# Split words loaded behind later rows instead of ahead of the first rows, and waited for on TensorE

## The chip, the cores and the metric

The kernel runs on one core of a Trainium2 chip. The metric is the device time of one execution in microseconds (us), lower is better. Three runs of the kernel before gave 651.44, 649.25 and 651.31 us, median 651.31 us. Everything read from the inside comes from one execution recorded by the hardware profiler.

Names of engines: TensorE (PE, matrix products; its weight loads are PEld), VectorE (DVE), ScalarE (ACT), GpSimd (POOL) and SyncE (SP, which here only issues DMAs).

## The reference, cut to what matters

One transformer layer on 2 x 1024 tokens of width 256: modulated layer norm, causal attention with 16 heads, a gated residual, a second modulated layer norm, and a mixture of experts with a shared expert. The change lies in the mixture of experts.

```python
cw = _combine_weights(xt, gate_w)              # 4 of 16 experts per token
for e in range(E):
    a = _swiglu(xt @ expert_up_w[e].T)         # 256 -> 2 x 176 -> 176
    out = out + cw[:, e:e + 1] * (a @ expert_down_w[e].T)
out = out + _swiglu(xt @ shared_up_w.T) @ shared_down_w.T
```

## The kernel before, in words

The kernel has three parts in time: attention (with the layer norms and the routing worked in between), the shared expert (20 steps, until about 450 us), and the routed experts in blocks of 128 rows (from about 454 us to 620 us), followed by the gathering of the four outputs of each token.

**Blocks.** Every token's normalised row is written to the stretch of each of its four experts in `chosen_rows` in DRAM (`send_rows`, an indirect DMA from GpSimd, L1167). The stretches are then worked off in NB = 79 blocks of 128 rows, experts in rising order, every expert with at least one block. For block b: SyncE loads its rows into one of four buffers G (`load_block(b)`, L977, 132 KB); TensorE turns them (`turn_unit(b)`, L2369); ScalarE rounds them (xh, L1418) and VectorE takes the rest (xl, L1931), then finds the places that the results go to (ytmp L1938, YIX L1942); TensorE multiplies with the expert's up words (`up_unit(b)`, L2415, six products); the gate is applied (sg, act_a, ah, al); TensorE turns that (`turn_act`, L2427) and multiplies with the down words (`down_unit`, L2439 to L2444); ScalarE copies the result (Y, L1439) and GpSimd scatters it (L1233).

TensorE's order within step s is: `up_unit(s)`, `turn_act(s-1)`, `turn_unit(s+2)`, `down_unit(s-2)`. `turn_unit(b)` needs the rows of block b landed and xl of block b-1 made, since there is one PSUM bank for turned rows. SyncE issues the load of block b >= 4 when block b-4 was turned and its places are found (`t1_ps`, `yix_step`); SyncE works its list strictly in order, and all its DMAs go through one queue.

**Words.** The weights of an expert ("words") are kept as a high and a low part, 1088 KB together. Items 0 and 1 are the shared expert's halves, item 2 + e is expert e. Items 2 to 10 are loaded raw (608 KB each) and split on ScalarE and VectorE during the shared expert. Items 11 to 17 (experts 9 to 15) were split by GpSimd during attention and stored to DRAM; `load_final(k)` (L887) brings item k back as a whole, 1088 KB, through SyncE's queue, once its place in SBUF is free (`place_free`). These seven are the split words of which the change speaks. Block b belongs to an expert of at most b, so blocks up to 8 cannot need any of the seven.

**Where SyncE issues what.** The table `POST_SP` says what SyncE does after each step of the shared expert, and `BLOCK_SP` what it does behind the load of a block's rows. Before, items 11 and 12 stand ahead of block 0's rows, 13 and 14 behind block 3's, 15, 16 and 17 behind those of 5, 6 and 8; and SyncE waits for item b+2 before it issues the rows of block b, for b = 9 to 15.

**The seam.** At the end of the shared expert TensorE does the last down products of chunk 3 (`s_down_tiles(3, 0)` and `(3, 1)`, six products each, L2335), four products that serve only to keep it busy (`idle_products`, L2381), and `turn_unit(0)`. Before, `turn_unit(0)` stands between the two groups of six. On VectorE the two last pairs of `s_add` (L1923 and L1927) stand on either side of `turn_low(0)`, which makes xl of block 0.

Of the kernel before, what the change touches and what calls it, by code (L numbers as in the profile page):

```python
# [48 lines left out]
NSH = 2  # L49
# [6 lines left out]
NW = NSH + NE  # L56
# [61 lines left out]
def interleave():  # L118
# [74 lines left out]
PRE = NSH + 9  # L193
# [5 lines left out]
WORDS_OUT, WORDS_IN = LOW_MADE + 48, LOW_MADE + 48 + 16  # L199
# [40 lines left out]
EARLY_LOADS = {6: (3, 4, 5), 7: (6,)}  # L240
POST_SP = {
    -1: [("store", 2), ("load", 7)], 2: [("turned", 2)], 6: [("store", 3)], 7: [("turned", 3)], 9: [("load", 8), ("load", 9)],
    11: [("pads", 0, 16)], 12: [("load", 10), ("final", 11), ("final", 12)],
}

LAST_OUT = 5
# [45 lines left out]
SN = len(S_ORDER)  # L292
# [10 lines left out]
assert all(PLACE[NSH + e] == NSH + e + sum(d for first, d in PLACE_STEPS if e >= first) for e in range(NE))  # L303
BLOCK_DVE = {1: [("lo", 10)]}

BLOCK_SP = {3: [("final", 13), ("final", 14)], 5: [("final", 15)], 6: [("final", 16)], 8: [("final", 17)]}
for _table, _lead in ((BLOCK_DVE, 5), (BLOCK_SP, 3)):
    assert all(_s <= _p[1] - _lead for _s in _table for _p in _table[_s])

# [20 lines left out]
def program(nc, x, wqk, bqk, wv, bv, wout, bout, cT, wmod, wgate, wsh, wexp, qkd, modrows, hTd, xd, padd, zd, wd, out):  # L330
    with ExitStack() as ctx:

        def sem(name):
            return ctx.enter_context(nc.semaphore(name))
# [273 lines left out]
        w_raw = [sem(f"landed{i}") for i in range(NW)]  # L608
# [5 lines left out]
        pads = sem("pads")  # L614
# [148 lines left out]
        def _(sp):  # L763
# [188 lines left out]
            def load_block(b):  # L952
                if b == 0:
                    sp.wait_ge(tab_ready, 1)
                if b % SP_LOAD == 0:
                    n = min(SP_LOAD, NB - b)
                    _, values = nc.values_load_multi_w_load_instructions(
                        rbt[0:1, b:b + n], engines=(mybir.EngineType.SP,), min_val=0, max_val=XROWS // P - 1,
                        skip_runtime_bounds_check_because="a block lies in its expert's stretch or behind all of them")
                    where.update({b + k: v for k, v in enumerate(values)})  # L960
                if b == 0:
                    for c in range(NC):
                        sp.wait_ge(xs_out[c], 16 * TPC * TOPK)
                    sp.wait_ge(pad_out, 16 * NE)

                    for k in range(PRE, NW):
                        sp.wait_ge(w_raw[k], WORDS_OUT)
                if b >= GRING:

                    sp.wait_ge(t1_ps, b - GRING + 1)  # L970
                    sp.wait_ge(yix_step, 2 * (b - GRING) + 2)


                sp.wait_ge(w_lo, NSH + min(b, PRE - NSH - 1) + 1)
                if PRE <= b + NSH < NW:
                    sp.wait_ge(w_raw[b + NSH], WORDS_IN)
                sp.dma_start(G[b % GRING][:, :], xd.rearrange("(n p) w -> n p w", p=P)[bass.ds(where[b], 1)].rearrange(  # L977
                    "a p w -> p (a w)")).then_inc(g_in[b % GRING], 16)

            def work(piece):  # L980
                if piece[0] == "store":
                    store_turned(piece[1])
                if piece[0] == "turned":
                    load_turned(piece[1])
                if piece[0] == "pads":
                    pad_experts(sp, mybir.EngineType.SP, piece[1], piece[2])
                if piece[0] == "load":
                    load_words(piece[1])
                if piece[0] == "final":
                    load_final(piece[1])  # L990
# [4 lines left out]
            for b in range(NB):  # L995
                load_block(b)
                for piece in BLOCK_SP.get(b, ()):
                    work(piece)
# [476 lines left out]
        def _(dve):  # L1475
# [98 lines left out]
            for c in range(NC):  # L1574
# [15 lines left out]
                for v in range(2):  # L1590
# [6 lines left out]
                    b, kt = c // (S // CH), (c % (S // CH)) * TPC + 2 * v  # L1597
# [238 lines left out]
            def work(piece):  # L1836
                what = piece[0]
                if what == "res":
                    residual(piece[1], piece[2])
                if what == "stats":  # L1840
                    statistics(piece[1], piece[2])
                if what == "aggr":
                    averages(piece[1], piece[2])
                if what == "rows":
                    make_rows(piece[1], piece[2])
                if what == "soft":
                    soften(piece[1])
                if what == "ta":
                    copy_out(piece[1], piece[2])
                if what == "route":  # L1850
                    route(piece[1], piece[2], piece[3])
                if what == "norm":
                    normalise(piece[1])
                if what == "tot":
                    totals()
                if what == "tab":
                    block_tables()
                if what == "lo":
                    low_words(dve, nc.vector, piece[1])
                if what == "xl":  # L1860
                    rows_low(piece[1])
# [39 lines left out]
            def s_multiply(c, f):  # L1901
                i, n = FC * c + f, FEATS[f]
                dve.wait_ge(s_silu, i + 1)
                if i >= 2:
                    dve.wait_ge(s_low, i - 1)
                nc.vector.tensor_tensor(s_act[i % 2][0:n, :], s_up[i % 2][1][0:n, :], s_gate[i % 2][0:n, :],
                                        ALU.mult).then_inc(s_mult, 1)

            def s_rest(c, f):
                i, n = FC * c + f, FEATS[f]  # L1910
                dve.wait_ge(s_high, i + 1)
                nc.vector.tensor_tensor(s_al[i % AHR][0:n, :], s_act[i % 2][0:n, :], s_ah[i % AHR][0:n, :].bitcast(F32),
                                        ALU.subtract).then_inc(s_low, 1)
# [15 lines left out]
            def turn_low(u):  # L1929
                dve.wait_ge(xh_done, u + 1)  # L1930
                nc.vector.tensor_tensor(xl[u % 2][:, :], xbank[:, 0:H], xh[u % 2][:, :].bitcast(F32),  # L1931
                                        ALU.subtract).then_inc(xl_done, 1)
                find_outputs(u)
# [10 lines left out]
            for s in range(-1, SN):  # L1944
                if s >= 0 and S_ORDER[s][0] == "u":
                    s_multiply(*S_ORDER[s][1:])
                for piece in POST_DVE.get(s, ()):
                    work(piece)
                if s >= 0 and S_ORDER[s][0] == "u":
                    s_rest(*S_ORDER[s][1:])  # L1950
                if s >= 0 and S_ORDER[s][0] == "d" and not any(s in late for late in LATE_SUMS.values()):
                    s_add(*S_ORDER[s][1:])
                for d in LATE_SUMS.get(s, ()):
                    s_add(*S_ORDER[d][1:])
                for piece in POST_DVE.get(s + 0.5, ()):
                    work(piece)
                if s == SN - 2:

                    turn_low(0)

# [59 lines left out]
        def _(pe):  # L2020
# [362 lines left out]
            for s in range(-1, SN):  # L2383
                if s >= 0:
                    (s_multiply if S_ORDER[s][0] == "u" else s_down_tiles)(*S_ORDER[s][1:])
                if s in IDLE_PE:
                    idle_products(s)
                for piece in POST_PE.get(s, ()):
                    work(piece)
                if s == SN - 2:  # L2390
                    turn_unit(0)

            expert = {}
# [4 lines left out]

            def up_unit(u):
                pe.wait_ge(xl_done, u + 1)  # L2400
                if u >= 2:
                    pe.wait_ge(a_done, u - 1)

                if u % IDX_LOAD == 0:
                    if u == 0:
                        pe.wait_ge(tab_ready, TAB_STEPS)
                    n = min(IDX_LOAD, NB - u)
                    _, values = nc.values_load_multi_w_load_instructions(
                        ebt[0:1, u:u + n], engines=(mybir.EngineType.PE,), min_val=0, max_val=NE - 1,
                        skip_runtime_bounds_check_because="the table's entries are counts, clamped on VectorE to "  # L2410
                        "the last expert")
                    expert.update({u + k: v for k, v in enumerate(values)})
                for k in range(KH):
                    for n, (x_part, first) in enumerate(((xh, 0), (xh, HIW), (xl, 0))):
                        ins = nc.tensor.matmul(ubank[u % 2][:, 0:2 * EI], x_part[u % 2][:, k * P:(k + 1) * P],  # L2415
                                               words(u, first + k * 2 * EI, 2 * EI), start=(k == 0 and n == 0),
                                               stop=(k == KH - 1 and n == 2))
                ins.then_inc(u_ps, 1)
# [109 lines left out]
```

## Time and profile before

| what | value |
|---|---|
| median of 3 runs | 651.31 us (649.25 to 651.44) |
| span of the profiled execution, first to last instruction | 644.6 us |
| TensorE busy | 582.1 us, 90% of the span |
| VectorE, ScalarE, GpSimd busy | 76%, 59%, 52% |
| mean granted TensorE clock | 0.976 |
| bytes moved by DMA | 113.62 MB, 176 GB/s over the span |
| chain of work that ended last, TensorE's share | 24% |

The total time of the profiled execution itself is not given beside its span; the median of the runs is 6.7 us above the span, and that difference is the start and the end of the program, which lie outside the recorded instructions. Times in the text are microseconds from the start of the span. A clock of 1.00 is 2.4 GHz, 0.50 is 1.2 GHz. The DMA share is the mean busy share of the core's 16 DMA engines.

### The profile page before, as it was taken

Reading aid. Unit: us, or ns where it says so; the run is one execution under the profiler, and the core shown is the slowest. Engines: PE = TensorE matmul, PEld = TensorE weight load, DVE = VectorE, ACT = ScalarE, POOL = GpSimd, SP = SyncE. Lnnn points to the kernel's source line nnn. Section 1 sums busy time; section 2 is a strip of 40 time slices with the busy share of each in tenths; the row PEclk is TensorE's granted clock in tenths of the full one; section 3 lists DMA queues with packets and bytes.
Section 4 is the critical chain, followed back from the end, with each engine's and each line's share of the span. In section 5 each row is a group of like instructions: output and inputs, shape, how many; then the busy total and the mean of one; then the engine's idle time right before and its main releaser. Section 6 shows DMA issues by size and latency. Waiting matters only on the chain. (4 is left out here: it accounts for less than half of the span.)

```text
span 644.6 us, 13664 instructions
## 1 busy us (share of the span) xinstructions
PE 582.1 (90%) x3960; PEld 395.7 (61%) x3960; DVE 487.5 (76%) x1415; ACT 382.8 (59%) x926; POOL 337.9 (52%) x585
## 2 busy tenths in 40 slices
PE   3879879999999999998997799997799999999996
PEld 3657533434343444444342378776799999999985
DVE  4888978888888868776967568898566766666648
ACT  3546437666766656655858552643356777776662
POOL 5524614455747527763738876774144444444430
PEclk9989969999999999998999989999799999999999
DMA  8349965961707273451305243665964444444498
GB/s 270 137 158 288 334 221 151 243 210 71 216 26 224 87 209 141 136 185 63 118 34 174 77 150 115 232 217 207 364 220 134 135 135 134 133 135 134 126 374 335
DMA packets 69066, 113.62 MB, mean 176 GB/s; under 512 B 12578, under 2 KB 51106, under 8 KB 67844
## 3 DMA queue, kind: packets, MB, share of 16 engines
q1 hardware_dynamic: 62036, 93.74, 45.3%
q0 software_dynamic: 6864, 19.01, 7.6%
q8 instruction: 34, 0.56, 0.4%
q14 instruction: 36, 0.29, 0.1%
q10 hardware_dynamic: 96, 0.01, 0.0%
HBM read 60.57 MB, written 49.94 MB: 171 GB/s over the span
## 5 line engine op out<-in xcount | busy, mean ns | idle before, releaser
L1377 ACT ACTIVATE Pr<-bank 128x512 f32<-128x512 f32 (+3 forms) x384 | 165.5, 494 | 94.8 <-PE bank L2166 91.1
L1517 DVE TENSOR_REDUCE mxA<-bank 128x1 f32<-128x128 f32 (+3 forms) x256 | 112.2, 484 | 23.9 <-PE bank L2062 23.7
L1233 POOL DMA_INDIRECT expert_rows<-Y,YIX x79 | 75.7, 959 | 104.0 <-DVE ytmp L1938 75.5
L2166 PE MATMUL bank<-Qs,Ks 99*128 99x512 bf16 (+3 forms) x384 | 118.6, 332 | 8.0 <-ACT Pr L1377 3.8
L2062 PE MATMUL bank<-Ks,Qs 96*128 96x512 bf16 (+3 forms) x384 | 122.1, 334 | 2.2 <-DVE mxA L1517 1.3
L1517 DVE TENSOR_REDUCE mxB<-bank 128x1 f32<-128x512 f32 x128 | 81.5, 681 | 13.5 <-PE bank L2062 13.4
L2152 PE MATMUL bank<-Pr,Vst 128*32 128x512 f32 (+3 forms) x768 | 83.4, 507 | 4.4 <-POOL Pr L1217 4.4
L1167 POOL DMA_INDIRECT chosen_rows<-Hx,pos x64 | 69.9, 1093 | 21.1 <-issue 17.5
L2415 PE MATMUL bank<-W,xh 128*128 x316 | 78.3, 329 | 0.4 <-issue 0.4
L1215 POOL TENSOR_TENSOR tick<-ident 128x1 f32<-128x1 f32 x128 | 25.4, 198 | 100.5 <-ACT Pr L1377 99.7
L2166 PEld LDWEIGHTS bank<-Qs,Ks 99*128 99x128 bf16 x384 | 36.0, 98 | 61.4 <-ACT Pr L1377 38.7
L2060 PE MATMUL bank<-mask,identb 128*128 128x128 bf16 x256 | 55.1, 227 | 7.7 <-DVE mxA L1517 5.3
L1968 DVE TENSOR_TENSOR act_a<-bank,sg 128x176 f32<-128x176 f32 x79 | 27.0, 342 | 45.3 <-ACT sg L1424 45.2
L2062 PEld LDWEIGHTS bank<-Ks,Qs 96*128 96x128 bf16 x384 | 38.1, 99 | 28.8 <-DVE mxA L1517 6.1
L1217 POOL TENSOR_SCALAR_AFFINE_SELECT Pr<-Pr 128x256 f32<-128x256 f32 x128 | 53.3, 416 | 0.0
L2415 PEld LDWEIGHTS bank<-W,xh 128*128 128x128 f32 x316 | 52.3, 189 | 1.3 <-issue 1.0
L2415 PE MATMUL bank<-W,xl 128*128 x158 | 51.3, 325 | 0.0
L1424 ACT ACTIVATE sg<-bank 128x176 f32<-128x176 f32 x79 | 25.1, 317 | 37.4 <-PE bank L2415 37.4
L2060 PEld LDWEIGHTS bank<-mask,identb 128*128 128x128 bf16 x256 | 25.1, 98 | 30.0 <-DVE mxA L1517 13.6
L1439 ACT ACTIVATE Y<-bank 128x256 f32<-128x256 f32 x79 | 30.3, 384 | 13.7 <-PE bank L2444 5.4
L1931 DVE TENSOR_TENSOR xl<-bank,xh 128x256 fp32r<-128x256 f32 x79 | 32.9, 416 | 5.8 <-ACT xh L1418 5.8
L2369 PE MATMUL bank<-ident,G 128*128 128x128 f32 x158 | 30.9, 278 | 6.0 <-DMA G<-chosen_rows 6.0
(254 smaller groups left out, 1314.8 us busy)
## 6 DMA issues: line engine op xcount, KB each, us to landing
G<-chosen_rows SPq DMA_DIRECT2D x79, 132.0 KB
Z<-expert_rows SPq DMA_DIRECT2D x16, 512.0 KB, 12.3
W<-expert_words SPq DMA_DIRECT2D x7, 1088.0 KB, 7.1
qk_parts<-AP SPq DMA_DIRECT2D x16, 384.0 KB, 5.0
Qs<-qk_parts SPq DMA_DIRECT2D x16, 384.0 KB, 4.2
Ks<-qk_parts SPq DMA_DIRECT2D x8, 768.0 KB, 9.0
Wraw<-in_wexp SPq DMA_DIRECT2D x9, 608.0 KB, 5.1
SA<-in_wexp SPq DMA_DIRECT2D x7, 608.0 KB, 10.5
```

What stands on the lines that cost most here:

```text
L1167: nc.gpsimd.indirect_dma_start(out=xd, out_offset=bass.IndirectOffsetOnAxis(ap=pos[:, c * TPC + t, j:j + 1], axis=0), in_=chosen(c)[:, t, ...
L1217: nc.gpsimd.affine_select(out=v, in_=v, compare_op=ALU.is_ge, fill=0.0, base=0, pattern=[[0, 2], [1, P]], channel_multiplier=-1).then_inc( ...
L1233: nc.gpsimd.indirect_dma_start(out=zd, out_offset=bass.IndirectOffsetOnAxis(ap=YIX[:, b:b + 1], axis=0), in_=Y[b % YRING], in_offset=None) ...
L1377: nc.scalar.activation(Pr[(2 * s + j // 2) % 4][:, j % 2, 0:w], ebank[p % RING][:, 0:w], ACT.Exp, scale=SCALE).then_inc(exp_done, EXP)
L1517: nc.vector.tensor_reduce(dst, mbank[u % RING][:, 0:w], AX.X, ALU.max).then_inc(m_red, 1)
L1931: nc.vector.tensor_tensor(xl[u % 2][:, :], xbank[:, 0:H], xh[u % 2][:, :].bitcast(F32), ALU.subtract).then_inc(xl_done, 1)
L2060: nc.tensor.matmul(mbank[u % RING][:, w - P:w], identb[:, :], mask[:, :], start=True, stop=False, skip_group_check=True)
L2062: nc.tensor.matmul(mbank[u % RING][:, 0:w], Qs[slot][0:NPR, i // TPC, j, (i % TPC) * P:(i % TPC + 1) * P], Ks[slot][0:NPR, j, k0:k0 + w], ...
L2152: ins = nc.tensor.matmul(pvb[32 * j:32 * j + 32, q0:CH], Vst[slot][:, kt, 32 * j:32 * j + 32], Pr[(2 * s + j // 2) % 4][:, j % 2, 0:w], st ...
L2166: nc.tensor.matmul(ebank[p % RING][:, 0:CH - q0], Ks[slot][0:NAUG, j, kt * P:(kt + 1) * P], Qs[slot][0:NAUG, qc, j, q0:CH], start=True, st ...
L2369: ins = nc.tensor.transpose(xbank[:, k * P:(k + 1) * P], G[u % GRING][:, k * P:(k + 1) * P], ident[:, :])
L2415: ins = nc.tensor.matmul(ubank[u % 2][:, 0:2 * EI], x_part[u % 2][:, k * P:(k + 1) * P], words(u, first + k * 2 * EI, 2 * EI), start=(k == ...
```

## The change

The seven loads of split words move to later places on SyncE: items 11 to 17 now stand behind the rows of blocks 4, 6, 8, 9, 11, 12 and 14. SyncE no longer waits for their landing; TensorE waits for item u+2 ahead of the up products of block u, u = 9 to 15. And `turn_unit(0)` on TensorE and `turn_low(0)` on VectorE move behind the last step of the shared expert.

```diff
 POST_SP = {
...
-    11: [("pads", 0, 16)], 12: [("load", 10), ("final", 11), ("final", 12)],
+    11: [("pads", 0, 16)], 12: [("load", 10)],
 }
...
-BLOCK_SP = {3: [("final", 13), ("final", 14)], 5: [("final", 15)], 6: [("final", 16)], 8: [("final", 17)]}
+BLOCK_SP = {4: [("final", 11)], 6: [("final", 12)], 8: [("final", 13)], 9: [("final", 14)], 11: [("final", 15)], 12: [("final", 16)],
+            14: [("final", 17)]}
...
                 sp.wait_ge(w_lo, NSH + min(b, PRE - NSH - 1) + 1)
-                if PRE <= b + NSH < NW:
-                    sp.wait_ge(w_raw[b + NSH], WORDS_IN)
...
-                if s == SN - 2:
+                if s == SN - 1:
 
                     turn_low(0)
...
-                if s == SN - 2:
+                if s == SN - 1:
                     turn_unit(0)
...
             def up_unit(u):
                 pe.wait_ge(xl_done, u + 1)
+                if PRE <= u + NSH < NW:
+                    pe.wait_ge(w_raw[u + NSH], WORDS_IN)
```

The new lines shift the numbers, so the same row load is L977 before and L976 now, a load of split words L887 and L888.

First place: SyncE ahead of the first block's rows (Wraw7 is the last raw load, W the split words, the TENSOR_LOAD reads four block numbers, an ISA row is a wait, G0 is the first of four row buffers). Before:

```order
L864 DMA Wraw7_125<-in_wexp 128x1216
L887 DMA W_117<-expert_words 128x2176 x2
L957 TENSOR_LOAD rbt_78
L977 ISA
L977 DMA G0_167<-chosen_rows 128x264
```

Now:

```order
L865 DMA Wraw7_125<-in_wexp 128x1216
L958 TENSOR_LOAD rbt_78
L976 ISA
L976 DMA G0_167<-chosen_rows 128x264
L976 ISA
```

The two loads of words that stood ahead of the first row load are gone from there.

Second place: SyncE behind the rows of block 3 (G0, G1 and G2 are now the buffers of blocks 4, 5 and 6). Before:

```order
L887 DMA W_117<-expert_words 128x2176 x2
L957 TENSOR_LOAD rbt_78
L977 ISA
L977 DMA G0_167<-chosen_rows 128x264
L977 ISA
L977 DMA G1_168<-chosen_rows 128x264
L887 DMA W_117<-expert_words 128x2176
```

Now:

```order
L976 DMA G3_170<-chosen_rows 128x264
L958 TENSOR_LOAD rbt_78
L976 ISA
L976 DMA G0_167<-chosen_rows 128x264
L888 DMA W_117<-expert_words 128x2176
L976 ISA
L976 DMA G1_168<-chosen_rows 128x264
L976 ISA
L976 DMA G2_169<-chosen_rows 128x264
L888 DMA W_117<-expert_words 128x2176
```

The two loads ahead of block 4's rows are gone too; one load stands behind the rows of block 4 and one behind those of block 6.

Third place: TensorE at the seam (the products into bank7 are the last group of the shared expert, those into bank0 the four that keep it busy, those into bank3 turn the rows of blocks 0 and 1). Before:

```order
L2335 MATMUL bank6<-W_117,s_al1_149 128x256
L2369 MATMUL bank3<-ident_53,G0_167 128x128 x2
L2335 MATMUL bank7<-W_117,s_ah1_148 128x256 x2
L2335 MATMUL bank7<-W_117,s_al1_149 128x256
L2335 MATMUL bank7<-W_117,s_ah1_148 128x256 x2
L2335 MATMUL bank7<-W_117,s_al1_149 128x256
L2381 MATMUL bank0<-W_117 128x512 x4
L2369 MATMUL bank3<-ident_53,G1_168 128x128 x2
L2408 TENSOR_LOAD ebt_77
```

Now:

```order
L2334 MATMUL bank6<-W_117,s_al1_149 128x256
L2334 MATMUL bank7<-W_117,s_ah1_148 128x256 x2
L2334 MATMUL bank7<-W_117,s_al1_149 128x256
L2334 MATMUL bank7<-W_117,s_ah1_148 128x256 x2
L2334 MATMUL bank7<-W_117,s_al1_149 128x256
L2380 MATMUL bank0<-W_117 128x512 x4
L2368 MATMUL bank3<-ident_53,G0_167 128x128 x2
L2368 MATMUL bank3<-ident_53,G1_168 128x128 x2
L2409 TENSOR_LOAD ebt_77
```

The turn of block 0's rows stood ahead of the last group; it stands behind the four products now, right ahead of the turn of block 1, which waits for xl of block 0 (`xl_done`). VectorE's order moves alike: xl, ytmp and YIX of block 0 stand behind the last pair of additions instead of ahead of it. On ScalarE and GpSimd no instruction moves.

## Rows read from the trace of the kernel before

**Rows 1.** Page, part 2: granted TensorE clock in 40 slices of the span.

```profile
PEclk9989969999999999998999989999799999999999
```

**Rows 2.** Chain of work that ended last: start us, length us, what.

```profile
445.67 0.02 SPq L849
...
447.56 6.25 DMA G<-chosen_rows
...
462.38 7.57 DMA G<-chosen_rows
```

**Rows 3.** Waits of TensorE, 445 to 480: us in total, times, longest.

```profile
PE bank L2369 <- DMA G<-chosen_rows: 6.0, 3, 4.7
```

**Rows 4.** Timeline, SyncE and TensorE: start, length, instruction [idle before <-releaser].

```profile
445.81 0.83 SPq L887 DMA_DIRECT2D W<-expert_words  x2
...
447.56 1.92 SPq L977 DMA_DIRECT2D G<-chosen_rows  x4
...
448.13 0.50 PE L2335 MATMUL bank<-W,s_ah 96*128 96x256 f32 x2 [1.02 <-DVE s_al L1912]
...
448.83 0.28 PE L2335 MATMUL bank<-W,s_al 96*128 96x256 f32 x1
...
453.85 0.69 PE L2369 MATMUL bank<-ident,G 128*128 128x128 f32 x2 [4.75 <-DMA G<-chosen_rows]
...
457.32 0.63 PE L2369 MATMUL bank<-ident,G 128*128 128x128 f32 x2
```

**Rows 5.** Timeline of VectorE, 448 to 456.

```profile
449.40 0.68 DVE L1923 TENSOR_TENSOR Y<-bank,GBr 128x512 f32<-128x512 f32 x1
...
450.12 0.69 DVE L1927 TENSOR_TENSOR X<-X,Y 128x512 f32<-128x512 f32 x1
...
454.99 0.42 DVE L1931 TENSOR_TENSOR xl<-bank,xh 128x256 fp32r<-128x256 f32 x1 [4.18 <-ACT xh L1418]
...
455.58 0.16 DVE L1942 TENSOR_REDUCE YIX<-ytmp 128x1 uint32<-128x4 f32 x1
```

**Rows 6.** Timeline of TensorE: ten warming products at the full clock.

```profile
429.99 2.43 PE L2381 MATMUL bank<-W 128*128 128x512 f32 x10
```

**Rows 7.** Stretches: PE, PEld, DVE, ACT, POOL busy; clock, DMA share, GB/s.

```profile
453.85:458.35 4.50, 4.50 (x17) 4.00 (x18) 2.10 (x5) 0.74 (x2) 0.00 (x0) 0.50 0.93 351
...
301.34:304.37 3.03, 3.03 (x14) 0.62 (x13) 2.40 (x9) 0.98 (x2) 0.55 (x2) 0.50 0.03 5
...
446.90:474.10 27.20, 20.14 (x123) 18.14 (x123) 17.12 (x56) 11.02 (x32) 4.18 (x5) 0.87 0.96 363
...
450.00:457.00 7.00, 3.15 (x12) 2.86 (x13) 2.59 (x7) 0.38 (x1) 0.00 (x0) 0.61 1.01 397
```

**Rows 8.** DMA queues, 500 to 600: packets, MB, time as share.

```profile
q1 hardware_dynamic: 7147, 6.71, 27.0%
...
q0 software_dynamic: 2400, 6.56, 16.4%
```

**Rows 9.** DMA issues, 445 to 480: KB each, median us to landing.

```profile
W<-expert_words SPq DMA_DIRECT2D x7, 1088.0 KB, 7.1
```

**Rows 10.** Timeline, TensorE's turns of rows and one SyncE row load.

```profile
462.85 0.44 PE L2369 MATMUL bank<-ident,G 128*128 128x128 f32 x2 [0.70 <-DMA G<-chosen_rows]
...
469.99 0.44 PE L2369 MATMUL bank<-ident,G 128*128 128x128 f32 x2 [0.58 <-DMA G<-chosen_rows]
...
472.10 0.38 PE L2369 MATMUL bank<-ident,G 128*128 128x128 f32 x2
...
474.06 0.33 SPq L977 DMA_DIRECT2D G<-chosen_rows  x1
...
484.66 0.38 PE L2369 MATMUL bank<-ident,G 128*128 128x128 f32 x2
...
486.67 0.38 PE L2369 MATMUL bank<-ident,G 128*128 128x128 f32 x2
```

**Rows 11.** Timeline of TensorE behind an earlier idle stretch.

```profile
300.88 0.23 PE L2060 MATMUL bank<-mask,identb 128*128 128x128 bf16 x1 [1.63 <-DVE mxA L1517]
```

## The prediction, made before the changed kernel ran

> **What bounds the kernel now.** I first read the clock line of the page [rows 1]: TensorE is granted nearly its full clock everywhere; the lowest of the late slices, a 7, is the 29th, some 16 us from 451 on. That is the seam between the shared expert and the blocks. The chain of waits is next, and there the reader is to see what the seam hangs on: the last scattered rows have landed at 445.67, SyncE issues block 0's rows at 447.56, and the chain then stands 6.25 us on that load; a later row load holds it for 7.57 us [rows 2]. TensorE's waits for 445 to 480 say the same: 6.0 us in three waits for rows, the longest 4.7 [rows 3]. The timeline shows why a 132 KB load takes so long: two loads of split words were issued at 445.81, ahead of it on the same queue [rows 4]. TensorE ends a group of six products at 449.11, stands until 453.85, and runs at 1.2 GHz until 458.35 [rows 4, 7]. Behind the seam two more turns of rows wait 0.70 and 0.58 us [rows 10]; from there the turns follow each other every 2.01 us (484.66, 486.67), bound by TensorE alone [rows 10]. Whatever the turn of block 15 (486.67) gains or loses is therefore gained or lost at the end, since blocks 16 to 78 and all behind them are unchanged. I do the sum at that turn. It is made against the span of 644.6 us; the median of the runs lies 6.7 us higher, and I carry that difference over unchanged.
>
> **Part 1, no words ahead of the first rows.** Item 11's place asked for the rows that landed at 445.67, and so does the first row load. What SyncE needs from the end of the two word issues (446.64) to block 0's issue is 0.92 us [rows 4], with the reading of block numbers in it, which now lies ahead of the landing. I put block 0's issue at 446.5, 1.1 us earlier. The DMA engines start about 1.1 us behind an issue (445.81, busy from 446.9), the rows are 0.54 us of data (below) and land 1.0 us later at least: 449.1. At the worst, 6.25 us as now, it is 452.75. I take 449.1, since nothing stands ahead any more.
>
> **Part 2, the turn of block 0 moved behind the last products.** TensorE goes on from 449.11 with the last six products (0.98 us as the group before, 448.13 to 449.11 [rows 4]) and the four that keep it busy, 2.43 / 10 x 4 = 0.97 us at full clock [rows 6]: 450.8 with the overlap of neighbours. So block 0's rows have 1.7 us of slack. The moved step has a price on VectorE: xl of block 0 stands behind two more additions now. They start where the last pair ends, 450.81 [rows 5], take 0.7 us each, and xl (0.42 us) is done at 452.7. The turn of block 1 waits for it, so TensorE stands from 451.05 to 452.75, a new wait of 1.7 us, with all of block 0 queued behind. The turn of block 1 comes at 452.75 instead of 457.32: 4.6 us won. Half a microsecond more comes from block 0's products, which ran their first 0.8 us at half clock [rows 7], and the two later waits that this queue caused, 0.70 and 0.58 us, would go too: 6.4 us in all, if nothing new were late. Block 15 would turn at 480.3.
>
> **Part 3, the words behind later rows.** The seven loads are the same, 1088 KB each [rows 9]; they start later. Before, the queue ran from 446.9 to 474.1 almost without a gap: share 0.96, 363 GB/s [rows 7]. In it are seven words, the rows of blocks 0 to 11 (that of block 12 is issued at 474.06 [rows 10]) and the scatters of five blocks. The price of a row load comes from the steady stretch, where 100 us hold 50 blocks: 27.0 us of the engines' time for the rows' queue and 16.4 us for the scatters' [rows 8], 0.54 and 0.33 us a block. A word is bounded from both sides: from the sum, (27.2 x 0.96 - 12 x 0.54 - 5 x 0.33) / 7 = 2.57 us; from the rate of a stretch that is nearly all words, 1.114 MB at 397 GB/s [rows 7], 2.81 us. I take 2.7. By this a load's landing lies behind the queue's end of its data: block 0, 446.9 + 2 x 2.7 + 0.54 = 452.8 against 453.81, 1.0 us; block 4 (four words and five rows ahead and with it), 460.4 against 462.8, 2.4 us; block 7 (six words, eight rows, two scatters), 468.1 against 469.95, 1.85 us [rows 4, 10]. I take 1.75.
>
> Now the queue starts over when block 4's rows are issued. That load waits for the places of block 0, which are found 0.75 us behind the start of its xl (454.99 to 455.74 [rows 5]), so at 453.0; issue at 453.2, the engines busy from 454.3. Each later row load follows the turn four blocks earlier by 1.96 us (472.10 to 474.06 [rows 10]), so a row load leads its own turn by about 6 us, three steps. A step's rows and scatter need 0.87 us of the engines, a word 2.7, and a step lasts 2.01 us: seven words within ten blocks are 27.6 us of transfer in 20 us. The queue must fall behind, and the rows stand in it behind the words. Block 10 (four words, seven rows, five scatters): 454.3 + 10.8 + 3.8 + 1.65 + 1.75 = 472.3, wanted at 470.3: 2.0 us of waits at the turns of blocks 9 and 10 together. Block 13 (six words, ten rows, eight scatters): 480.3, wanted at 476.3 + 2.0: another 2.0. Block 15 (seven words, twelve rows, nine scatters): 454.3 + 18.9 + 6.5 + 3.0 + 1.75 = 484.45, wanted at 484.3. It turns at 484.5 against 486.67 before: **2.2 us won**, and 4.2 of the 6.4 us given back. With 2.57 and a lag of 1.0 it is 482.8 (3.9 won), with 2.81 and 2.4 it is 485.9 (0.8 won).
>
> A rate lower than these is to be weighed: over the whole burst the queue moved 363 GB/s, over the words alone 397 [rows 7]. The Trainium skill, "DMA: Bandwidth & Descriptors", section Specifications, puts the limit of the memory at about 358 GB/s for each core. By that a word would be an estimated 3.1 us and block 15 would turn at 487.3. The trace disagrees with its 397 GB/s; the rule has its chance among the rivals.
>
> **Part 4, the waits moved from SyncE to TensorE.** Seven waits go from SyncE and seven come on TensorE. A word is issued behind the rows of a block that is five (item 11) to one (item 17) ahead of the first block that may need it. Item 17 stands ahead of block 15's rows in the queue, so it has landed when these have, at 484.45, and block 15's products come two steps, 4 us, behind the turn. So the waits cost nothing, cover 4 us; without that cover, what the word is late, with the turn and the down products of older blocks queued behind it. A wait that is passed is between nothing and the 0.02 us of a SyncE check in the chain [rows 2], at most 0.2 us for seven. On SyncE nothing is won by dropping them: the words had landed by then.
>
> **Rivals.**
> - *The queue is no bound.* Then all 6.4 us stay: 644.9. For it: engines' shares and landings are spread by 1.4 us in my three landings, and a row load that shares the engines with a word may finish earlier than a strict queue lets it. Against it: block 7's rows were 7.57 us under way behind words [rows 2].
> - *Words do not explain the seam.* If block 0's rows take 6.25 us whatever stands ahead, they land at 452.75, the turn of block 1 comes at about 453.8, 1.05 us later than planned, and the queue with it: 1.1 won, 650.2. Against it: the landings fit the sum.
> - *The slow queue.* If words move at the burst's 363 GB/s [rows 7], 1.114 MB take 3.1 us each, and block 15 turns at 454.3 + 21.7 + 9.5 + 1.75 = 487.3, 0.6 later than before: 651.9. The rule of the Trainium skill on the memory's limit, named in part 3, points this way.
> - *The clock, slower than before.* An idle stretch of 1.63 us at 300.88 [rows 11] was followed by 3.03 us at 1.2 GHz, 301.34 to 304.37 [rows 7], which costs 1.5 us of work; the 1.02 us at 448.13 [rows 4] was not followed by a fall. My new waits, 1.7 us at the seam and up to 2.0 at the turns of blocks 10 and 13, are of the first kind. A fall at the seam or behind block 10 only eats the next wait for rows. Falls behind block 13's and 15's waits have none to eat: two cost 3.0 us. It decides from 2.2 us on; with the slow end of the queue (0.8 won) it gives 653.5.
>
> **How the numbers follow.** Forecast 0.50, queue no bound 0.21, words not the cause 0.06, slow queue 0.12, clock 0.11. The likeliest is 651.3 - 2.2 = **649.1 us**, a span of 642.4; its own range is 647.4 to 650.5. The range of 644.6 to 652.6 reaches to the free queue on one side and past the slow queue on the other, and leaves out most of the clock's case and the tails. About 0.5% (3.3 us) is what a measurement of this kernel can tell from no change. Faster by more than that: nearly all of the free queue and the tail of the forecast, 0.29. Slower by more: a good half of the clock's case, 0.07. Within: 0.64.
>
> **What would show it.** Right: block 0's rows issued near 446.5 and no TensorE wait for them; a wait of about 1.7 us for VectorE's xl ahead of the turn of block 1 near 452.75; DMA share near 1.0 from 455 to 483; TensorE waits for rows at the turns of blocks 9 to 13, one to two us each and some 4 in all; block 15's turn near 484.5; no wait for words. Wrong: the turn of block 15 near 480 with no waits for rows (the queue is no bound), a TensorE wait for W ahead of the up products, the clock at 0.50 behind block 13, or a first landing still six us behind its issue.

## The result and the profile after

| | kernel before | kernel after |
|---|---|---|
| median of 20 runs, us | 651.38 | 648.78 |
| ratio, 95% interval | | 0.9967 (0.9952 to 0.9983) |
| span of the profiled execution | 644.6 | 646.8 |
| mean granted clock of it | 0.976 | 0.976 |

The kernel became 2.6 us faster by the medians, 2.1 us by the ratio; 649.1 was predicted. The profiled execution of after took 648.59 us, so only 1.8 us lie around its span (1.7 to 3.0 us in every execution whose span is on record). The 6.7 us that I put around the span of before were therefore mostly the distance between a quick execution and the median. The two spans must not be subtracted: the trace of after is already 3.8 us late at the seam, in code that the change doesn't touch. By the seam I mean from here on a point that both traces show, the start of the last group but one of shared products (448.13 in [rows 4], 451.90 in after), and I compare both from there.

The page's clock line of after, which answers to [rows 1]; the 29th slice is a 7 no longer:

```profile
PEclk9989959999999999998999979999999999999999
```

TensorE's waits of after, 452 to 490 (us in total, times, longest), which answer to [rows 3]:

```profile
PE bank L2368 <- DMA G<-chosen_rows: 2.9, 3, 1.2
PE bank L2368 <- DVE xl L1930: 1.6, 1, 1.6
...
PE bank L2416 <- issue: 0.6, 2, 0.4
PE bank L2428 <- DVE al L1975: 0.3, 1, 0.3
```

The wait of 4.7 us is gone, the predicted wait for xl is there, and three short waits for rows stand later. None is for a word. The timeline of after, which answers to [rows 4, 10] (start, length, instruction, idle time before it and its releaser), shows where:

```profile
449.76 7.34 SPq L976 DMA_DIRECT2D G<-chosen_rows  x5
...
451.90 0.50 PE L2334 MATMUL bank<-W,s_ah 96*128 96x256 f32 x2 [1.01 <-DVE s_al L1911]
...
454.36 0.38 PE L2368 MATMUL bank<-ident,G 128*128 128x128 f32 x2
...
456.38 0.41 PE L2368 MATMUL bank<-ident,G 128*128 128x128 f32 x2 [1.64 <-DVE xl L1930]
...
474.05 0.44 PE L2368 MATMUL bank<-ident,G 128*128 128x128 f32 x2 [1.21 <-DMA G<-chosen_rows]
...
477.64 0.44 PE L2368 MATMUL bank<-ident,G 128*128 128x128 f32 x2 [0.96 <-DMA G<-chosen_rows]
...
479.75 0.38 PE L2368 MATMUL bank<-ident,G 128*128 128x128 f32 x2
...
484.65 0.44 PE L2368 MATMUL bank<-ident,G 128*128 128x128 f32 x2 [0.72 <-DMA G<-chosen_rows]
...
489.05 0.38 PE L2368 MATMUL bank<-ident,G 128*128 128x128 f32 x2
```

Block 0's rows no longer hold TensorE (454.36, no wait). The waits for rows are those of blocks 9, 10 and 13. From the seam to the turn of block 15 it is 37.15 us, against 38.54 before (448.13 to 486.67): 1.4 us won in these two executions. The chain of waits, [rows 2] before, now runs through two later row loads:

```profile
455.90 0.34 DVE xl L1930
456.38 0.41 PE bank L2368 x2
...
465.85 8.15 DMA G<-chosen_rows
...
475.89 8.71 DMA G<-chosen_rows
```

A load of 132 KB is still 8 us under way behind the words, only at another place. The stretches (busy time of the engines, clock, DMA share, GB/s), against [rows 7]:

```profile
457.50:486.00 28.50, 25.02 (x169) 22.59 (x169) 18.93 (x79) 14.46 (x45) 8.62 (x9) 1.00 0.99 366
...
454.00:457.00 3.00, 1.15 (x7) 0.56 (x5) 2.48 (x6) 0.56 (x2) 0.00 (x0) 1.00 0.00 0
...
474.00:478.00 4.00, 2.90 (x18) 2.41 (x19) 1.50 (x6) 1.37 (x4) 0.96 (x1) 1.00 1.03 414
```

The DMA engines are full from 457.5 to 486, after some 4 us in which they move nothing at all (share 0.00 from 453.5 to 457.5, of which 3 us are shown). I take this idle time to be the price of the new places; e5 bears on it. The clock stays at 1.00 (2.4 GHz) through the seam, where before it fell to 0.50.

### The profile page after: what moved, and what is told of

It is laid out like the page before. It is cut to its first block and busy times, and to the rows that moved or that the text cites. A ratio compares the mean times of both kernels' runs of the same rounds, so it can differ in the third digit from the quotient of the medians.

```text
span 646.8 us, 13657 instructions
## 1 busy us (share of the span) xinstructions
PE 585.1 (90%) x3960; PEld 395.6 (61%) x3960; DVE 488.4 (75%) x1415; ACT 383.2 (59%) x926; POOL 339.1 (52%) x585
## 5 line engine op out<-in xcount | busy, mean ns | idle before, releaser
L2323 PE MATMUL bank<-XH,W 128*128 128x512 f32 (+1 forms) x96 | 33.1, 409 | 1.6 <-DVE s_act L1905 1.3
```

The lines of the kernel that those rows point to most:

```text
L2323: ins = nc.tensor.matmul(s_up[i % 2][g][0:n, :], Wsh[:, w:w + n], x_c, start=(k == 0 and m == 0), stop=(k == KH - 1 and m == 2))
```

## The experiments

My theory: the words cost what the 16 DMA engines' time costs between the first rows and the rows of block 15, and the two waits taken away at the seam come back in part behind blocks 9 to 13. Rivals: the words cost by their place in SyncE's queue; the moved turn alone makes the gain. All ratios are to the kernel before on the same chip, with their 95% interval; the last column is the turn of block 15 behind the seam in the one traced execution.

| run | ratio | interval | block 15 |
|---|---|---|---|
| before | | | 38.54 |
| after | 0.9967 | 0.9952 to 0.9983 | 37.15 |
| after again | 0.9964 | 0.9937 to 0.9991 | 36.88 |
| e1, turn back | 0.9955 | 0.9927 to 0.9983 | 36.03 |
| e2, turn alone | 1.0011 | 0.9987 to 1.0035 | 41.23 |
| e4, short words | 0.9909 | 0.9878 to 0.9939 | 32.69 |
| e5, two words early | 0.9916 | 0.9884 to 0.9949 | 35.45 |
| e6, two early, turn back | 0.9925 | 0.9894 to 0.9957 | 36.14 |
| e7, SyncE waits | 1.0072 | 1.0042 to 1.0101 | 43.53 |
| e8, other queue | 0.9971 | 0.9944 to 0.9998 | 37.60 |
| e9, three early | 0.9928 | 0.9902 to 0.9954 | 35.37 |
| e10, three early, turn back | 0.9962 | 0.9936 to 0.9988 | 35.46 |

One execution stands behind the last column, and it doesn't order runs that lie close (the clock at other places, for one, is not the same in each). The ratios decide. Two things can be read over all twelve traces. From the turn of block 15 to the end of the span they take 157.7 to 158.5 us (644.6 - 486.67 = 157.9 before, 646.8 - 489.05 = 157.8 after), so what block 15 gains behind the seam is indeed gained at the end. But the seam itself starts between 448.1 (before) and 455.6 (e5), and that scatter of single executions is larger than the change. The traces of e5 and e6 are the slowest executions of their runs (650.50 us against a median of 645.07, and 650.72 against 645.94), that of e1 the second slowest (650.81 against 647.24).

**The kernel after, once more.**

> The changed kernel once more, for a second trace on the chip of these runs: ratio 0.995 to 0.998, the turn of block 15 37 us behind the start of the last but one group of the shared expert's products, three waits for rows of 2.5 to 3.5 us together.

Measured 0.9964, row waits 2.3 us in three (a little under the range), xl 1.64: the same picture. At block 15 these two executions differ by 0.3 us.

**e1: the turn of block 0 back between the two last groups.**

```diff
-                if s == SN - 1:
+                if s == SN - 2:
                     turn_low(0)
...
-                if s == SN - 1:
+                if s == SN - 2:
                     turn_unit(0)
```

> The changed kernel with the turn of block 0 (TensorE) and its xl (VectorE) back ahead of the last step of the shared expert; the words stay behind the later rows. Theory (the rows' queue sets when block 15 turns, and the queue starts when block 0's places are found): xl of block 0 no longer stands behind two pairs of additions, the 1.6 us wait for it ahead of the turn of block 1 goes, block 4's rows are issued some 1.3 us earlier and everything behind them too: about 647.5 us, ratio to before 0.994 to 0.996, 1 to 1.5 us under the changed kernel (0.9967). Rival (the moved turn is what won the time): the gain goes, ratio 0.999 to 1.001. Second rival (only the waits for rows count and they stay): ratio 0.9965.

TensorE's waits of e1, 440 to 490:

```profile
PE bank L2368 <- DMA G<-chosen_rows: 2.8, 3, 1.2
...
PE bank L2368 <- DVE xl L1930: 0.3, 1, 0.3
```

Measured 0.9955, as the theory had it; the interval holds the ratio of after too, so by the runs alone it is not settled. The trace says that moving the turn costs the wait for xl, 1.64 instead of 0.31 us. With the words gone from ahead of the rows the old place of the turn is no worse.

**e2: the moved turn alone, on the kernel before.** (The edit is that of e1 the other way round.)

> The kernel before with only the turn of block 0 and its xl moved behind the last step of the shared expert; the words stay ahead of the rows. Theory: the last products and the four that keep TensorE busy run while block 0's rows are on their way, so the turn of block 1 comes about 2 us earlier, but the rows of blocks 4 and 7 still land behind the words at about the same time, so most is given back there: ratio 0.998 to 1.000. Rival (the moved turn is what won the time): ratio 0.9967 as the changed kernel.

The turns of blocks 0, 1 and 9 in e2, and a stretch behind the last of them:

```profile
456.67 0.69 PE L2369 MATMUL bank<-ident,G 128*128 128x128 f32 x2 [2.98 <-DMA G<-chosen_rows]
458.38 0.66 PE L2369 MATMUL bank<-ident,G 128*128 128x128 f32 x2 [1.02 <-DVE xl L1931]
...
478.26 0.44 PE L2369 MATMUL bank<-ident,G 128*128 128x128 f32 x2 [1.99 <-DMA G<-chosen_rows]
...
480.00:482.00 2.00, 2.00 (x9) 1.93 (x9) 0.00 (x0) 0.32 (x1) 0.96 (x1) 0.50 0.43 125
```

Measured 1.0011: nothing won, and the interval leaves out the rival's 0.9967. The wait for block 0's rows shrinks to 2.98 us, since TensorE comes later, but the rows land as late as ever, and the xl wait comes on top. With e1 it follows that the gain of the change doesn't come from the moved turn; it comes from the words' places, together with the waits that e7 looks at.

**e4: short words.** Each of the seven loads brings the first eighth of its columns, and experts 9 to 15 are computed with another expert's words; all instructions stay.

```diff
-    sp.dma_start(W[:, PLACE[k], :].bitcast(F32), wd[k - PRE])...
+    sp.dma_start(W[:, PLACE[k], 0:EW // 8].bitcast(F32), wd[k - PRE][:, 0:EW // 8])...
```

> The changed kernel in which each of the seven loads brings only the first eighth of a word's columns, and experts 9 to 15 are computed with the words of another expert: the transfer of the words is left out, everything else is as it was. Theory (the seven words hold up the rows of blocks 9, 10 and 13): TensorE's waits for rows at these turns, 2.9 us in the trace of the changed kernel, vanish, and what a drained TensorE loses behind them with the register loads: 645.0 to 646.0 us, ratio 0.990 to 0.992. Rival (these waits come from the rows' own late issue): 648.8 us, ratio 0.9967, the waits stay.

The waits of TensorE, 452 to 495, the loads of words, and the turn of block 15:

```profile
PE bank L2368 <- DVE xl L1930: 1.6, 1, 1.6
PE bank L2416 <- issue: 0.4, 1, 0.4
PE bank L2428 <- DVE al L1975: 0.3, 1, 0.3
...
W<-expert_words SPq DMA_DIRECT2D x7, 136.0 KB, 2.4
...
483.97 0.38 PE L2368 MATMUL bank<-ident,G 128*128 128x128 f32 x2
```

Measured 0.9909, no wait for rows. So seven eighths of the words' bytes hold 37.15 - 32.69 = 4.5 us between the seam and block 15 in the kernel after (4.2 against its second trace), where I had worked out 4.2 given back. Of the 4.5, 2.9 stand as waits for rows, and 1.0 in the steps behind the waits at blocks 9 and 13, which without any wait of their own last 0.62 and 0.40 us longer than a steady one (477.64 - 474.05 = 3.59 us to block 10, with 0.96 of wait, where a steady step has 2.01); behind the wait at block 10 it is only 0.10. I read this as TensorE's instruction queue running dry and filling again, which no run isolates. A sum made of waits alone misses it.

**e5: two words early.** Items 11 and 12 behind block 3's rows, into the idle time of the DMA engines, the others at every second block.

```diff
-BLOCK_SP = {4: [("final", 11)], 6: [("final", 12)], 8: [("final", 13)], 9: [("final", 14)], 11: [("final", 15)], 12: [("final", 16)],
-            14: [("final", 17)]}
+BLOCK_SP = {3: [("final", 11), ("final", 12)], 5: [("final", 13)], 7: [("final", 14)], 9: [("final", 15)], 11: [("final", 16)],
+            13: [("final", 17)]}
```

> The changed kernel with items 11 and 12 behind the rows of block 3 (where the DMA engines stood idle for 4 us), and items 13 to 17 behind the rows of blocks 5, 7, 9, 11 and 13. Theory (seven words in ten blocks are more than the queue can move, and the idle stretch ahead of them is lost transfer time): the queue ends about 4.5 us earlier, the waits for rows at blocks 9 to 13 vanish or shrink under 0.5 us each, block 4's rows are just in time: 645.5 to 646.5 us, ratio 0.991 to 0.993. Rival (any word close ahead of rows costs its landing): block 4's rows wait behind two words, 2 to 3 us are lost there and the time is 648 to 650 us, ratio 0.996 to 0.999.

TensorE's waits, 455 to 495, the stretch that was empty in after, and the two around the wait for block 12's rows:

```profile
PE bank L2368 <- DMA G<-chosen_rows: 2.0, 1, 2.0
PE bank L2368 <- DVE xl L1930: 1.6, 1, 1.6
...
458.00:462.00 4.00, 1.94 (x12) 1.43 (x11) 2.88 (x9) 0.77 (x2) 0.00 (x0) 1.00 1.01 413
...
482.00:486.00 4.00, 1.99 (x15) 1.73 (x15) 1.46 (x7) 1.06 (x4) 0.96 (x1) 1.00 1.02 403
486.00:490.00 4.00, 4.00 (x31) 3.96 (x31) 2.50 (x12) 2.59 (x8) 1.92 (x2) 1.00 0.48 170
```

Measured 0.9916, and its interval ends just below where that of after begins. Of the runs that keep the computation whole it has the lowest ratio, but e6 and e9 (0.9925 and 0.9928) can't be told from it. The waits at blocks 9, 10 and 13 went, as the theory had it; one of 2.0 us at block 12, where under 0.5 was expected, came in their place. The trace accounts for 37.15 - 35.45 = 1.7 us of the 3.3 us between the two ratios; where the rest lies I can't show from one execution. Nor does the run split the gain between the two early words and the new spacing of the other five.

**e6: both, e5's table and e1's turn.**

> Both edits that won alone: the turn of block 0 back ahead of the shared expert's last step, and items 11 and 12 behind the rows of block 3, 13 to 17 behind those of blocks 5, 7, 9, 11 and 13. Theory (two different losses, the wait for xl at the seam and the queue): the gains add, as far as the queue lets them: 0.9955 and 0.9916 against 0.9967 of the changed kernel give 0.990 to 0.991, 644.0 to 644.7 us on a before of 650.2 to 651. Rival (both only shift the same queue): ratio as with the second edit alone, 0.9916, or worse, since block 4's rows are asked for 1.3 us earlier behind the same two words.

Waits of e6, 440 to 495, and the stretch behind the wait:

```profile
PE bank L2368 <- DMA G<-chosen_rows: 2.7, 1, 2.7
...
PE bank L2368 <- DVE xl L1930: 0.3, 1, 0.3
...
482.00:486.00 4.00, 3.69 (x19) 3.67 (x20) 0.74 (x4) 1.15 (x4) 0.96 (x1) 0.61 0.48 166
```

Measured 0.9925, with an interval that holds both the sum of the gains (0.990 to 0.991) and e5's ratio: by the runs it is open whether they add. In the traced execution they don't. Of the 1.3 us won at the seam a part came back as a longer wait for block 12's rows (2.7 for 2.0), and behind that the granted clock was 0.61, so the next turn came 3.33 us later instead of 2.17. That is the fall that I had feared for after and that did not come there.

**e7: SyncE waits for the words, at the new places.**

```diff
                 sp.wait_ge(w_lo, NSH + min(b, PRE - NSH - 1) + 1)
+                if PRE <= b + NSH < NW:
+                    sp.wait_ge(w_raw[b + NSH], WORDS_IN)
...
                 pe.wait_ge(xl_done, u + 1)
-                if PRE <= u + NSH < NW:
-                    pe.wait_ge(w_raw[u + NSH], WORDS_IN)
```

> The changed kernel with the waits for the seven words given back to SyncE: ahead of the rows of block b, b = 9 to 15, instead of TensorE ahead of the up products of block b. Theory: a word is issued one to five blocks ahead and lands 8.2 us later (median of the changed kernel), so SyncE stands for items 14 to 17 and the rows of blocks 12 to 15 are issued late, block 15's some 5 us late; 1.5 to 5 us are lost: 650 to 654 us, ratio 1.000 to 1.005. Rival (it makes no difference which engine waits): ratio 0.9967.

SyncE's waits (450 to 495), TensorE's (440 to 495), and two stretches:

```profile
SPq L977 <- DMA W<-expert_words: 13.3, 4, 3.9
...
PE bank L2370 <- DMA G<-chosen_rows: 6.4, 5, 2.6
PE bank L2370 <- DVE xl L1932: 1.6, 1, 1.6
...
457.00:458.00 1.00, 1.00 (x5) 1.00 (x4) 0.16 (x1) 0.00 (x0) 0.00 (x0) 0.50 1.10 223
...
486.00:490.00 4.00, 2.83 (x12) 2.83 (x13) 0.71 (x3) 0.77 (x2) 0.38 (x1) 0.60 0.55 167
```

Measured 1.0072, slower than before and by more than either theory said. SyncE stands 13.3 us for words and issues the rows behind that late. In this execution the clock also fell to 0.50 right behind the wait for xl, of the same length as in after, which is a part of the 43.53. The edit that I priced at nothing decides the sign: at the new places SyncE's waits cost more than the change wins, and TensorE's in their stead cost nothing that the trace of after shows (no wait for W). At the old places SyncE's waits were free: from 440 to 500 the trace of before has none for a word. So I expect nothing from the moved waits alone; no run tests that.

**e8: the words on ScalarE's DMA queue**, issued by ScalarE at about the same times, the rows alone on SyncE's.

```diff
+BLOCK_ACT = {-1: BLOCK_SP[4], 1: BLOCK_SP[6], 3: BLOCK_SP[8], 4: BLOCK_SP[9], 6: BLOCK_SP[11], 7: BLOCK_SP[12], 9: BLOCK_SP[14]}
...
+                for piece in BLOCK_ACT.get(s, ()):
+                    final_words(piece[1])
```

> The changed kernel with the seven loads of words issued by ScalarE on its own DMA queue, at about the same times, and the rows' loads alone on SyncE's queue. Theory A (rows wait because they stand behind a word in the order of one queue): rows no longer wait, TensorE's three waits for rows vanish, the words land later but have 4 us to spare: 645 to 646.5 us, ratio 0.991 to 0.993. Theory B (rows wait because the 16 DMA engines are short of time, whatever the queue): the waits for rows stay or turn into TensorE waits for words, ratio 0.996 to 0.998.

```profile
W<-expert_words ACTq DMA_DIRECT2D x7, 1088.0 KB, 7.6
...
PE bank L2385 <- DMA G<-chosen_rows: 3.2, 5, 0.9
...
478.82 9.51 DMA G<-chosen_rows
```

Its DMA issues (446 to 490), TensorE's waits (440 to 495) and a row load in the chain: the rows have a queue of their own and still come late, 3.2 us in five waits, one load 9.51 us under way, and the ratio is that of after; the interval leaves out Theory A's 0.991 to 0.993. It is not the order within one queue. The Trainium skill, "DMA: Bandwidth & Descriptors", section Issuing engines are not separate DMA queues, says that transfers issued by different engines end on the same 16 DMA engines and interleave; this run agrees with it.

**e9 and e10: three words early**, with the turn as in after and as before.

```diff
+BLOCK_SP = {3: [("final", 11), ("final", 12), ("final", 13)], 6: [("final", 14)], 9: [("final", 15)], 12: [("final", 16)],
+            14: [("final", 17)]}
```

> As the kernel after, with items 11, 12 and 13 behind block 3's rows and 14, 15, 16, 17 behind those of blocks 6, 9, 12 and 14: eight of the words' microseconds go into the stretch in which the DMA engines stand idle, and behind it a word comes every three steps, 6 us, of which it and three steps' rows and scatters need 5.3. Theory A (the time of the 16 engines between the first rows and block 15's rows is all that the words cost, and it is there if it is used from the start): no wait for rows at all, or under 0.5 us; block 15 turns about 33 to 33.7 us behind the last-but-one group of shared products (37.15 in the kernel after, 35.45 with two words early, 32.69 with short words); ratio to the kernel before 0.989 to 0.992. Theory B (a word that stands in the queue delays the rows behind it whatever the spacing, since a row load's landing lies behind three words): block 4's or 5's rows come late by one to three us at the turn of block 4 or 5; block 15 at 35 us or later; ratio 0.992 to 0.995.

> The same table as the run before it, with the turn of block 0 back between the two last groups of shared products. Theory A (the gains add as long as the queue has time left): the wait for VectorE's xl falls from 1.6 to 0.3 us, no row wait longer than 1 us comes in its place, 1.0 to 1.3 us more are won, ratio 0.987 to 0.990. Theory B (each microsecond won at the seam comes back as a wait for rows, as with two words early, where a longer wait for rows, 2.7 us, was followed by a stretch at half clock): row waits of 1 us or more at the turns of blocks 4 to 6 or 12, ratio as without the edit or up to 0.001 worse.

Waits for rows of e9 (440 to 495) and two stretches of it, the first nearly all words:

```profile
PE bank L2368 <- DMA G<-chosen_rows: 3.2, 2, 1.7
...
456.00:460.00 4.00, 4.00 (x26) 3.76 (x26) 2.97 (x13) 1.52 (x5) 0.00 (x0) 1.00 1.01 427
...
476.00:480.00 4.00, 4.00 (x32) 3.96 (x31) 3.15 (x15) 2.53 (x8) 1.89 (x3) 1.00 0.87 311
```

The same of e10, and the stretch behind its wait:

```profile
PE bank L2368 <- DMA G<-chosen_rows: 2.9, 2, 2.7
...
464.00:468.00 4.00, 4.00 (x19) 3.93 (x20) 1.13 (x5) 1.43 (x4) 0.96 (x1) 0.57 0.89 346
```

e9 went by Theory B. So did e10's waits, but its ratio is 0.0034 above e9's, where B allowed 0.001 (the two intervals overlap). Three words ahead delay the rows of block 4 (1.53 us in e9, 2.72 in e10, where TensorE comes earlier and the clock falls behind the wait), and in e9 the rows of block 15 wait 1.70 us although the DMA share between 468 and 480 is only 0.87 to 0.92: a load with a word just ahead of it came late although the mean share was below 1. Spacing by the mean demand was not enough.

## Why the prediction was right, step by step

- *Around the span.* Misread, as told above. It did no harm, because the forecast subtracts a difference from the median; the span that I named (642.4) is wrong.
- *Part 1, the first rows.* Issued 1.63 us ahead of the seam by forecast, 2.14 in the trace; landed without a wait. Right; "words don't explain the seam" is out, since the turn came 4.6 us behind the issue (449.76 to 454.36), where the load alone took 6.25 before.
- *Part 2, the moved turn.* The wait for xl was 1.7 by forecast and is 1.64 in after (1.6 in each run with its turn and no words ahead); block 1 turned 4.62 us behind the seam by forecast, 4.48 in the trace (9.19 before). Right.
- *Part 3, no queue.* Block 15 at 480.3 meant 32.17 us behind the seam; e4 gives 32.69. The half microsecond goes with two things that come whatever the words do: steps 5 and 6 took 2.61 and 2.46 us in e4 and 2.60 and 2.62 in after, against 2.10 and 2.29 before (TensorE waits 0.3 us for al in step 5, which on VectorE stands behind a `lo` subtraction, L694 and L696), and TensorE stood 0.4 us on issue behind the wait for xl. I had no term for them.
- *Part 3, the queue.* 4.2 us given back by forecast, 4.5 by e4 and after (4.2 by the second trace). The waits stood at blocks 9, 10 and 13, as named. At 9 and 10 they came to 1.21 + 0.96 = 2.2 us together, as forecast (2.0); at 13 it was 0.72 us and not 2.0, and the longer steps behind the waits, for which I had no term, made up for most of that. The sum was right partly by luck.
- *The rate.* The Trainium skill's limit of about 358 GB/s ("DMA: Bandwidth & Descriptors", Specifications) does not hold in this case: after moved 414 GB/s for 4 us, e9 427. Over a whole burst, rows and scatters included, after moved 366 GB/s, much as before (363), and yet block 15 turned 37.15 us behind the seam, where the slow queue's 487.3 meant 39.2. The slow queue is out, and e4 puts "the queue is no bound" out on the other side.
- *Part 4, the waits.* On TensorE they cost nothing: no wait for W in after. But "on SyncE nothing is won by dropping them" holds only at the old places, where the words had landed. At the new places e7 shows 1.0072 with them against 0.9967 without. This step was wrong as I put it: I priced the removal against the kernel before, not against the kernel that the other edits make.
- *The clock.* In after no wait, 1.64 us at the seam the longest, was followed by a fall. In e7 the same 1.64 us was (0.50), and in e6, e7 and e10 the falls stood behind the long waits for rows; 1.99 us in e2 was followed by one, 2.01 in e5 not. So the rival's mechanism is real and comes in some executions; that it costs the end something in after, no trace shows.

Block 15 comes 1.4 and 1.7 us earlier in the two traces of after; 2.2 was forecast, and the medians differ by 2.6 (by the interval 1.1 to 3.1). The forecast stands with its mechanism; between 1.4 and 2.6 the single executions can't decide. That 649.1 lies only 0.3 us from the median is therefore partly luck.

## What to carry to other kernels

When large loads are moved out of the way of a small one, ask what the DMA engines do in the time that comes free: here they stood idle for some 4 us, and the bytes then came all at once in front of the next small loads; using that idle time for two of seven words, with the others spaced anew, took the ratio from 0.9967 to 0.9916. Price each edit against the kernel that the other edits make: a wait that costs nothing at the old places cost 1% at the new ones. And a wait's price is not its length: the step behind one took 0.1 to 0.6 us more than a steady one in after, and behind the longest (2.58 to 2.98 us, in e2, e6, e7 and e10) the clock was lower.

## What the runs showed of the hardware

- A 132 KB load behind split words took 8.15 and 8.71 us in after; with a queue of its own one still took 9.51 us (e8), and the waits for rows were 3.2 us against 2.9.
- Stretches that are nearly all words moved 413 to 427 GB/s (e5, e9) at a share of 1.01; a stretch with row loads and scatters in it moved 366 GB/s at 0.99 (after).
- The granted clock after a restart of TensorE is not told by the idle time alone: 0.50 behind 1.64 us in e7 and 1.00 behind the same wait in after, 0.50 behind 1.99 us in e2 and 1.00 behind 2.01 us in e5, 0.61 and 0.57 over the stretch behind 2.68 and 2.72 us in e6 and e10. What else decides, these runs don't tell.
